# Two attention heads in two halves of the array's rows, K stored once

**Profiler page.** How to read it: one execution, slowest core, us unless ns; L and a number is a source line. 1 busy time by engine, 2 the same in 40 slices (tenths; PEclk the granted TensorE clock), 3 DMA queues, 4 the chain that set the end, 5 groups by cost and what they waited for, 6 DMA issues and landing times.

```text
span 279.2 us, 7450 instructions
## 1 busy us (share of the span) xinstructions
PE 227.6 (82%) x2520; PEld 159.0 (57%) x2520; DVE 201.5 (72%) x510; ACT 133.4 (48%) x316; POOL 120.6 (43%) x270
## 2 busy tenths in 40 slices
PE   0597697959999989996627899999999866778991
PEld 0444365637777766763304677787877556445550
DVE  7779746676588868847767548888886572897884
ACT  1114445623566656683350356767777631034340
POOL 5297555872243423435332224234324430066664
PEclk9999599975799999999955569999999995799999
DMA  7902499905756557104065855445400000001111
GB/s 202 273 14 93 143 294 276 336 0 117 185 146 183 152 130 187 61 5 116 0 189 150 210 135 155 106 92 116 117 6 5 2 1 0 0 0 39 41 38 38
DMA packets 47328, 30.39 MB, mean 109 GB/s; under 512 B 3246, under 2 KB 46776, under 8 KB 47288
## 3 DMA queue, kind: packets, MB, share of 16 engines
q1 hardware_dynamic: 45216, 28.92, 38.7%
q10 hardware_dynamic: 2080, 1.05, 1.4%
HBM read 16.00 MB, written 13.63 MB: 106 GB/s over the span
## 4 chain that ended last, share of the span: by engine, by line
PE 56%; DMA 13%; DVE 12%; issue 7%; ACT 5%; POOL 4%; SPq 1%; DVEq 1%; POOLq 0%; ACTq 0%
PE ps L420 11%; PE ps L433 11%; PE ps L409 10%; DMA qst<-shift_t 8%; PE ps L536 7%; PE ps L458 4%; PE ps L375 3%; DMA raw<-in_L_attn_Wv 2%; PE ps L450 2%; PE ps L376 2%; DVE acc L887 2%; POOL part L938 2%; PE ps L477 2%; DMA qst<-scratch 2%; DVE xh L707 1%
## 5 line engine op out<-in xcount | busy, mean ns | idle before, releaser
L751 DVE TENSOR_REDUCE smax<-ps 128x4 f32<-128x512 f32 x128 | 82.3, 686 | 27.3 <-PE ps L409 24.6
L602 ACT ACTIVATE probs<-ps 128x512 f32<-128x512 f32 x128 | 68.9, 588 | 13.9 <-PE ps L420 13.8
L409 PE MATMUL ps<-kst,qst 96*128 96x128 bf16 x512 | 46.8, 241 | 8.9 <-DMA qst<-scratch 5.4
L409 PEld LDWEIGHTS ps<-kst,qst 96*128 96x128 bf16 x512 | 33.4, 107 | 24.4 <-issue 19.0
L420 PE MATMUL ps<-qst,kst 100*128 100x128 bf16 x512 | 43.4, 231 | 4.0 <-DMA qst<-shift_t 3.8
L433 PE MATMUL ps<-probs,vpad 128*32 128x128 f32 x1024 | 42.9, 287 | 0.0
L420 PEld LDWEIGHTS ps<-qst,kst 100*128 100x128 bf16 x512 | 33.4, 103 | 8.2 <-DMA qst<-shift_t 5.8
L536 PE MATMUL ps<-experts_s,xe 128*128 128x384 f32 (+1 forms) x96 | 32.0, 482 | 5.8 <-DVE acc L887 4.0
L969 POOL TENSOR_TENSOR shift<-smax,zeros 128x16 bf16<-128x16 f32 x32 | 7.1, 221 | 65.8 <-DVE smax L751 65.8
L433 PEld LDWEIGHTS ps<-probs,vpad 128*32 128x32 f32 x1024 | 25.2, 112 | 8.7 <-issue 5.2
L536 PEld LDWEIGHTS ps<-experts_s,xe 128*128 128x128 f32 x96 | 18.1, 200 | 19.4 <-issue 7.5
(11 more groups left out here) (121 smaller groups left out, 351.4 us busy)
## 6 DMA issues: line engine op xcount, KB each, us to landing
scratch<-part SPq DMA_DIRECT2D x16, 384.0 KB, 3.2
qst<-scratch SPq DMA_DIRECT2D x16, 384.0 KB, 4.2
kst<-scratch SPq DMA_DIRECT2D x32, 192.0 KB, 4.3
scratch<-part SPq DMA_DIRECT2D x16, 256.0 KB, 3.3
scratch<-part SPq DMA_DIRECT2D x16, 128.0 KB, 3.0
out<-hid SPq DMA_DIRECT2D x4, 256.0 KB, 2.3
hid<-in_x ACTq DMA_DIRECT2D x1, 768.0 KB, 7.1
experts_s<-in_L_ffn_expert_weights SPq DMA_DIRECT2D x1, 512.0 KB, 7.4
```

Of the source, the lines that this page charges most:

```text
L409: last = pe.matmul(ps01[:, a, N * (p % 4):N * (p % 4) + N], qst[0:ROWS, q, p, own], kst[0:ROWS, q, a, p, own], start=True, stop=True)
L602: nc.scalar.activation(probs[b.slot(2)][:, u, a, :, :].rearrange("m p n -> m (p n)"), ps23[:, a, :], ACT.Exp, scale=D ** -0.5).then_inc(S[ ...
L751: nc.vector.tensor_reduce(smax[b.slot(2)][:, a, 4 * u:4 * u + 4], ps01[:, a, :].rearrange("n (p m) -> n p m", p=4), AX.X, ALU.max).then_in ...
```

**Old kernel.**

| what | before |
| --- | --- |
| median of 3 timed runs | 279.96 us (278.77 to 280.94) |
| profiled execution, its span | 279.2 us |
| TensorE matmul busy | 227.6 us, 82%, 2520 instructions |
| VectorE busy | 201.5 us, 72% |
| ScalarE busy | 133.4 us, 48% |
| GpSimd busy | 120.6 us, 43% |

**Task.**

```
x = x + attn(layernorm(x))                 # q, k, v = heads(x @ W.T); rope(q), rope(k)
x = x + xattn(layernorm(x), ctx, ctx)      # with biases and an output projection
x = x + moe(layernorm(x))                  # softmax router, top 2 of 8

# attention, for each sequence b and head h:
attn = softmax(q @ k.T * 8 ** -0.5)        # 128 x 128
out  = attn @ v
```

**Patch.** The stack of a pair is taken apart: head 0 has rows 0 to 47 and its two shift rows 48 and 49, head 1 rows 64 to 111 and 112 and 113. K is stored once, without zero rows, so the zero fills go. Each matmul reads 48 or 50 rows of one half of the array, and the two heads' matmuls of a pair are issued in turn into the two PSUM banks, after the maxima (or exponentials) of both banks of the unit before are done. Loads of Q and of the shift become two DMAs each. The diff, without the counts on semaphores that follow from it:

```diff
--- before
+++ after
@@ -19,8 +19,8 @@
 TW = GB * N
 HALF = H // 2
 TERMS = 6
-ROWS = TERMS * 2 * D
-DEPTH = ROWS + 4
+ROWS = TERMS * D
+DEPTH = ROWS + 2
 SELF, CONTEXT, CROSS, FFN = "self", "context", "cross", "ffn"
 Q, K, CONTEXT_K = range(3)
 EPS = 1e-5
...
@@ -108,7 +108,7 @@
         vall = sb("vall", [128, B, C])
 
         qst = sb("qst", [128, 2, HALF, TW], BF16)
-        kst = sb("kst", [128, 2, 2, HALF, TW], BF16)
+        kst = sb("kst", [128, 2, HALF, TW], BF16)
         smax = [sb(f"smax{q}", [128, 2, HALF]) for q in range(2)]
         shift = [sb(f"shift{q}", [128, 2, 2, HALF], BF16) for q in range(2)]
         shift_t = [sb(f"shift_t{q}", [4 * HALF, N], BF16) for q in range(2)]
...
@@ -241,10 +241,9 @@
             sp.dma_start(experts_s[:, :, :], experts.rearrange("e h o -> h e o")).then_inc(experts_in, 16)
 
             sp.wait_ge(pool_const, 1)
-            sp.wait_ge(kst_zero, 3)
             for a in range(2):
-                sp.dma_start(kst[ROWS + 2 * a:ROWS + 2 * a + 2, :, a, :, :].rearrange("r q p n -> r q (p n)"),
-                             minus_ones[:, :].unsqueeze(1).broadcast_to([2, 2, HALF * TW])).then_inc(fill_out, 16)
+                sp.dma_start(kst[64 * a + ROWS:64 * a + DEPTH, :, :, :].rearrange("r q p n -> r q (p n)"),
+                             minus_ones[2 * a:2 * a + 2, :].unsqueeze(1).broadcast_to([2, 2, HALF * TW])).then_inc(fill_out, 16)
 
             def store_parts(ph, o, g, runs=range(3)):
 
...
@@ -266,23 +265,25 @@
             def load_q(ph, b):
 
                 tokens, ring, own = places(b)
-                sp.dma_start(qst[0:ROWS, ring, :, own],
-                             scratch[Q].rearrange("t (r p) n -> (t r) p n", p=HALF)[:, :, tokens]).then_inc(
-                    stack_in[ph, b % GB // 2], 16)
+                for a in range(2):
+                    sp.dma_start(qst[64 * a:64 * a + ROWS, ring, :, own],
+                                 scratch[Q].rearrange("t (d a p) n -> a (t d) p n", a=2, p=HALF)[a, :, :, tokens]).then_inc(
+                        stack_in[ph, b % GB // 2], 16)
 
             def load_k(ph, b):
 
                 tokens, ring, own = places(b)
                 src = scratch[K if ph == SELF else CONTEXT_K].rearrange("t (d a p) n -> a (t d) p n", a=2, p=HALF)
                 for a in range(2):
-                    sp.dma_start(kst[a:ROWS:2, ring, a, :, own], src[a, :, :, tokens]).then_inc(stack_in[ph, b % GB // 2], 16)
+                    sp.dma_start(kst[64 * a:64 * a + ROWS, ring, :, own], src[a, :, :, tokens]).then_inc(stack_in[ph, b % GB // 2], 16)
 
             def attend(ph):
                 for b in range(B):
 
                     sp.wait_ge(S[ph, "shift_sb"], b + 1)
-                    sp.dma_start(qst[ROWS:DEPTH, b // GB % 2, :, N * (b % GB):N * (b % GB) + N], shift_t[b % 2][:, :]).then_inc(
-                        shift_in[ph, b % 4], 16)
+                    for a in range(2):
+                        sp.dma_start(qst[64 * a + ROWS:64 * a + DEPTH, b // GB % 2, :, N * (b % GB):N * (b % GB) + N],
+                                     shift_t[b % 2][2 * HALF * a:2 * HALF * (a + 1), :]).then_inc(shift_in[ph, b % 4], 16)
 
                     if ph == SELF and 0 <= b - 2 < 3 * NG:
                         store_parts(CONTEXT, CONTEXT_K, (b - 2) // 3, ((b - 2) % 3,))
...
@@ -398,28 +399,33 @@
                              ((CROSS, "full"),)):
                     pe.wait_ge(S[read], NG)
 
-                def scores(b, u, a):
+                def scores(b, u):
 
                     q, own = b.ring(), slice(N * b.slot(4), N * b.slot(4) + N)
-                    if u == 0 and a == 0:
-                        if b.slot(2) == 0:
-                            pe.wait_ge(stack_in[ph, b.slot(4) // 2], b.turn(48, 48))
-                    need(pe, S[ph, "max_done"], b.count(4, 2 * u + a - 1))
+                    if u == 0 and b.slot(2) == 0:
+                        pe.wait_ge(stack_in[ph, b.slot(4) // 2], b.turn(64, 64))
+                    need(pe, S[ph, "max_done"], b.count(4, 2 * u))
                     for p in range(4 * u, 4 * u + 4):
-                        last = pe.matmul(ps01[:, a, N * (p % 4):N * (p % 4) + N], qst[0:ROWS, q, p, own], kst[0:ROWS, q, a, p, own],
-                                         start=True, stop=True)
-                    last.then_inc(S[ph, "s_ps"], 1)
-
-                def shifted(b, u, a):
+                        for a in range(2):
+                            half = slice(64 * a, 64 * a + ROWS)
+                            ins = pe.matmul(ps01[:, a, N * (p % 4):N * (p % 4) + N], qst[half, q, p, own], kst[half, q, p, own],
+                                            start=True, stop=True, tile_position=(64 * a, 0))
+                            if p % 4 == 3:
+                                ins.then_inc(S[ph, "s_ps"], 1)
+
+                def shifted(b, u):
 
                     q, own = b.ring(), slice(N * b.slot(4), N * b.slot(4) + N)
-                    if u == 0 and a == 0:
-                        pe.wait_ge(shift_in[ph, b.slot(4)], b.turn(16, 16))
-                    need(pe, S[ph, "exp_done"], b.count(4, 2 * u + a - 1))
+                    if u == 0:
+                        pe.wait_ge(shift_in[ph, b.slot(4)], b.turn(32, 32))
+                    need(pe, S[ph, "exp_done"], b.count(4, 2 * u))
                     for p in range(4 * u, 4 * u + 4):
-                        last = pe.matmul(ps23[:, a, N * (p % 4):N * (p % 4) + N], kst[0:DEPTH, q, a, p, own], qst[0:DEPTH, q, p, own],
-                                         start=True, stop=True)
-                    last.then_inc(S[ph, "r_ps"], 1)
+                        for a in range(2):
+                            half = slice(64 * a, 64 * a + DEPTH)
+                            ins = pe.matmul(ps23[:, a, N * (p % 4):N * (p % 4) + N], kst[half, q, p, own], qst[half, q, p, own],
+                                            start=True, stop=True, tile_position=(64 * a, 0))
+                            if p % 4 == 3:
+                                ins.then_inc(S[ph, "r_ps"], 1)
 
                 def weigh(b, r):
 
...
@@ -438,11 +444,9 @@
 
                 def step(t):
                     if live(t + 2):
-                        scores(t + 2, 0, 0)
-                        scores(t + 2, 0, 1)
+                        scores(t + 2, 0)
                     if live(t):
-                        shifted(t, 0, 0)
-                        shifted(t, 0, 1)
+                        shifted(t, 0)
                     b = t + 1
                     if live(b):
                         pe.wait_ge(S[ph, "shift_done"], b.count(1, 1))
...
@@ -677,7 +679,6 @@
         @block.vector
         def _(dve):
             nc.vector.memset(ones_row[:, :], 1.0).then_inc(dve_const, 1)
-            nc.vector.memset(kst[:, 0, :, :, :], 0.0).then_inc(kst_zero, 1)
 
             def take_stats(first, end):
                 for b in range(first, end):
...
@@ -810,7 +811,6 @@
             layernorm(x_stats, SELF, GB, B)
             dve.wait_ge(const_in, 16)
             nc.vector.tensor_copy(ident_b[:, :], ident_s).then_inc(dve_const, 1)
-            nc.vector.memset(kst[:, 1, 0, :, :], 0.0).then_inc(kst_zero, 1)
             groups(dve, project_self)
             dve.wait_ge(S[SELF, "rest"], 2 * NG)
             for g in range(NG):
...
@@ -979,7 +979,6 @@
                 steps(pool, step)
 
             def constants():
-                nc.gpsimd.memset(kst[:, 1, 1, :, :], 0.0).then_inc(kst_zero, 1)
                 nc.gpsimd.memset(zeros[:, :], 0.0)
                 for q in range(2):
                     nc.gpsimd.memset(vpad[q][:, :, :, :], 0.0)
```

More of the change, by code:

```diff
@@ L86, in build @@
         experts_s = sb("experts_s", [128, E, 128])
-        minus_ones = sb("minus_ones", [2, HALF * TW], BF16)
+        minus_ones = sb("minus_ones", [4, HALF * TW], BF16)
         falling = sb("falling", [128, E])
@@ L138, in build @@
             sem(n) for n in ("const_in", "self_weights_in", "weights_in", "x_first", "x_in", "ctx_in_done", "experts_in"))
-        pool_const, dve_const, kst_zero, w_ps, w_sb, fill_out = (
-            sem(n) for n in ("pool_const", "dve_const", "kst_zero", "w_ps", "w_sb", "fill_out"))
+        pool_const, dve_const, w_ps, w_sb, fill_out = (
+            sem(n) for n in ("pool_const", "dve_const", "w_ps", "w_sb", "fill_out"))
         x_stats = sem("x_stats")
@@ L468, in step @@
                     if live(t + 2):
-                        scores(t + 2, 1, 0)
-                        scores(t + 2, 1, 1)
+                        scores(t + 2, 1)
                     if live(t):
-                        shifted(t, 1, 0)
-                        shifted(t, 1, 1)
+                        shifted(t, 1)
                     b = t + -3
@@ L610, in step @@
                         if live(old):
-                            act.wait_ge(shift_in[ph, old.slot(4)], old.turn(16, 16))
```

(1 more changed line is left out.)

**Forecast.** The shift's DMA loop was taken to bound steps with loads: +5 to +11 us there, -3 in other steps and stage starts, -1 from zero fills, sum +1 to +7, likeliest +3. Forecast 283 us, range 273 to 293.

**Effect.** New time over old: 1.0738, so slower.

The kernel became slower: 301.28 us median of 4 runs (297.87 to 302.94) against 279.46 us before (4 runs), a ratio of 1.0738 with a 95% interval of 1.0661 to 1.0816. The profiled execution took 300.82 us with a span of 298.7 us.

The account below looks back on a forecast made before the run.

Parts of the forecast that it names:

- this loop: In steps with loads: shifted matmuls, transpose, ScalarE copy, DMA, next shifted matmuls; about 4.3 us, faster matmuls taking some 0.25 off.
- at most 1.0 us a step: Score-type matmuls of the attention stages: most that overlapping row halves could save, of 2.0 us a step; 32 us over 32 steps.
- +0.4 to +0.9 us for a pair of steps with loads: Attention stages: net loss from issuing the split shift and Q DMAs, over some twelve pairs, +5 to +11 us.
- The sum: Pairs with loads +5 to +11 us, other steps and stage starts -3, dropped zero fills -1: +1 to +7, likeliest +3.
- The +0.6 us for issuing Q's load in two: DMA issuer of the shift's queue: splitting Q's load adds another 0.6 us every second step, ahead of the shift.
- VectorE caps the gain: Steps without loads and stage starts: two maxima of 1.29 us, twice a step, limit the gain of 0.2 to 0.4 us each.
- The way to the other side: Attention steps: shift's landing does not move, each of 32 steps falls some 0.3 us to VectorE's pace, 270 us; faster 0.27.

**Why the prediction was wrong.**

**The main cause.** The change lost 21.8 us (301.28 after 279.46) because the small transfer of the softmax shift, on which the shifted matmuls of every step depend, landed later: in self attention 3.7 to 5.8 us after its issue began, on the chain of waits, where it had been 2.5 to 4.0. There are two reasons, and each taken back by itself undid most of the loss. First, the loads in the same queue move more slowly, since each now writes 48 neighbouring partitions: with the loads spread again over partitions 0 to 95, in the same number, the kernel took 282.75 us. Second, the shift itself became two DMAs: sent as one, with its high part only (which leaves the softmax as it is), the kernel took 286.1 us. With both taken back, and the new matmuls kept, it took 273.45 us, faster than before; in the kernel before, sending the high part only was worth 2.8 us of this. (With the loads spread, the row halves hold rows of the wrong head, so those kernels time the same work without giving the right sums.) Counted up from 273.45, the slower loads alone add 12.7 us, the second shift DMA with its bytes 9.3, and both together 27.8; why both cost more than their sum was not tried.

**Right: slower, and by this loop.** The prediction said that a round from the shifted matmuls over the transpose, the copy and the DMA back to the next shifted matmuls ties the steps, and that the split DMAs lengthen it while faster matmuls hardly shorten it. The trace shows it: the shift's DMA grew from 8% to 13% of the chain of waits and the DMA issuer from 1% to 7%, and the matmuls in halves were likely worth some 2 to 3 us where the shift no longer bound.

**Right: the matmuls.** The prediction took "at most 1.0 us a step" from them; it was 0.7, as sixteen matmuls (half a step's) went from 1.00 to 0.66 us.

**Wrong: "+0.4 to +0.9 us for a pair of steps with loads".** This is the step that failed, and with it the range of 273 to 293. The sum priced only the issue of more DMAs, some 0.65 us each, at +5 to +11 us in all, and had no term for loads whose bytes move more slowly. With the loads spread over the partitions, the second shift DMA cost 9.3 us (282.75 against 273.45, part of it for double the bytes), which is what the sum allowed. The slower loads, at nothing in the sum, cost 12.7 us with one shift DMA (286.1 against 273.45) and 18.5 with two (301.28 against 282.75). For the same 0.82 MB the DMA engines were busy 5.0 us in place of 3.6, and K's loads landed 5.2 us after their issue in place of 4.3. On the chain of self attention the last three rounds from one late shift (one that matmuls wait for) to the next took 9.9 us in place of 8.3 on average, +1.7 us for a pair of steps, and the two attention stages together grew by 21.0 us. The +0.6 us for issuing Q's load in two did not come at all: the four loads of a pair of steps were issued in 1.9 us, as the three before, since a load into 48 neighbours took 0.47 us to issue and a spread one 0.60 to 0.64. So the number of loads was the wrong suspect, and an issue does not cost the same whatever it carries. The notes of the Trainium skill bear on this: "SBUF — State Buffer", Door 1: The DMA port swizzle, says that partitions 0 to 63 reach only 8 of 16 ports and 64 to 127 the other 8, and that bandwidth depends on the number of ports reached. By that rule, each of the new loads has half the ports. The runs agree in direction: with the same packets and bytes, the DMA queue's share was 45.3% with loads into neighbours and 36.0% with spread ones; no run here looked at a port, or spread a load inside one half.

**Missed: the clock.** The prediction had no term for TensorE's clock. With the longer waits the granted clock over the two attention stages went from 0.90 and 0.89 to 0.71 and 0.74, so between its two levels of 1.2 and 2.4 GHz it spent much more time at the lower. After a wait of 2.25 us before shifted matmuls the granted clock was 0.50 for 3 us, and sixteen matmuls of probabilities times V took 1.01 us on the chain, against 0.57 at the full clock. It came back when the waits for the shift went: with both transfer changes undone it was 0.86 in both stages, though TensorE was then less busy than before the change (46.98 us of 57.2 in self attention, against 56.93 of 59.9). How much of the 21.8 us went through the clock, and how much through the waits alone, was not tried.

**Not the main cause: order and joint waits.** The prediction held that VectorE caps the gain as both banks are filled together. With the old order and the old waits put back, alone, the kernel took 299.4 us, although waits for the maxima fell from 17.0 to 4.2 us; an effect of a few microseconds is within its spread (294.1 to 305.3). The cap may be real where the shift does not bind, but no run shows it apart: with both transfer changes undone most steps of both stages take 3.5 to 3.8 us, where before most of cross attention's took 4.07 and the undisturbed ones of self attention 3.68, and there the score matmuls wait 18.1 us for the maxima and VectorE 22.4 us for the score matmuls.

**The way to the other side** was named as 270 us, if the shift's landing did not move and the steps fell to VectorE's pace. Its condition did not hold. Where it was made to hold, with both transfer changes undone, the time was 273.45 us, near to that, but part of the gain on before (some 2.8 us) came from the lighter shift.

**What to carry to other kernels.**

Before a layout is changed for the matmuls' sake, ask which partitions each load then writes, and what stands behind those loads in the queue: here a transfer of 8 KB on the loop waited for 768 KB that moved more slowly. Splitting a small DMA that a loop waits for cost a further issue of 0.6 us each round. A gain on the busiest engine can be undone by a loop through the DMA queue, and that engine's clock fell with the waits as well.

**What the runs showed of the hardware.**

- Loads of 192 KB into 48 neighbouring partitions landed after 4.0 and 5.2 us (median), into every second partition of 0 to 95 after 3.3 and 3.7 us, at the same count and the same bytes. One of the former took 0.47 us to issue, one of the latter 0.62 (medians).
- Dropping half the bytes of one 8 KB shift DMA a step, with its number unchanged, was worth 2.8 us in 279.5 in the kernel before (a ratio of 0.9867, 0.9823 to 0.9911).
- Matmuls of 48 and 50 rows in the two halves of the array ran 1.5 times as fast as those over 96 and 100 rows (sixteen in 0.66 us in place of 1.00), whether the halves were issued in turn or four of one and then four of the other.
